# A two-layer block on eight cores: the scan behind the last pair's turn, and the small jobs of the attention loop in other places

**Profile.** One profiled execution on the slowest core, in us unless ns is written; L12 is line 12 of the kernel. 1 busy time (PEld: TensorE's weight loads), 2 busy tenths in 40 slices (PEclk: granted clock), 3 DMA queues, 4 the chain that ended last, 5 costly groups with the idle time before them and its releaser, 6 DMA issues.

```text
span 269.8 us, 4993 instructions; the slowest of 8 cores (263.2 to 269.8 us)
## 1 busy us (share of the span) xinstructions
PE 224.6 (83%) x1783; PEld 108.7 (40%) x1783; DVE 177.4 (66%) x450; ACT 150.3 (56%) x291; POOL 108.4 (40%) x174
## 2 busy tenths in 40 slices
PE   6299765886589999998996997199976988999994
PEld 6164332121132334242431323067356546655683
DVE  3987456624489999998999899900148234676642
ACT  4346456334578687879784686032732275655630
POOL 5157888999999970000000008910000003322430
PEclk9659999559999999999997999559999799999999
DMA  5932666640189830000000060000000000000000
GB/s 134 172 47 55 132 138 105 107 74 0 25 195 283 224 139 2 1 2 2 0 2 0 2 234 7 0 0 0 2 0 0 2 0 0 0 0 4 4 0 19
DMA packets 11926, 14.26 MB, mean 53 GB/s; under 512 B 2573, under 2 KB 10302, under 8 KB 11390
## 3 DMA queue, kind: packets, MB, share of 16 engines
q1 hardware_dynamic: 10546, 13.05, 21.0%
q10 hardware_dynamic: 1356, 0.90, 1.5%
HBM read 8.21 MB, written 0.40 MB: 32 GB/s over the span
## 4 chain that ended last, share of the span: by engine, by line
PE 64%; DVE 19%; ACT 9%; issue 4%; DMA 3%; SPq 0%; DVEq 0%; ACTq 0%
PE ps L1020 13%; DVE tile_max L1151 8%; PE ps L1008 7%; PE ps L884 6%; ACT probs L814 4%; DVE w_in L1221 4%; PE ps L1484 4%; PE ps L1457 3%; PE ps L988 3%; PE ps L880 3%; PE ps L1468 3%; DMA x_sb<-x_in 3%; PE ps L1432 2%; PE ps L972 2%; PE ps L913 2%
## 5 line engine op out<-in xcount | busy, mean ns | idle before, releaser
L814 ACT ACTIVATE probs<-ps 128x656 f32<-128x656 f32 x128 | 85.1, 718 | 45.2 <-PE ps L1008 44.7
L1151 DVE TENSOR_REDUCE tile_max<-ps 128x1 f32<-128x512 f32 x140 | 88.4, 685 | 18.1 <-PE ps L884 12.4
L1020 PE MATMUL ps<-probs,arena 128*9 128x328 f32 x512 | 50.7, 469 | 8.1 <-ACT probs L814 8.0
L1008 PE MATMUL ps<-qop,arena 64*128 64x328 bf16 x256 | 36.8, 320 | 9.5 <-DVE qop L1252 8.1
L1399 POOL TENSOR_TENSOR rot_x<-rot_x,rinv 128x408 f32<-128x408 f32 x16 | 13.9, 866 | 69.4 <-DVE rinv L1625 69.3
L685 POOL TENSOR_TENSOR partsK<-partsK,xqT 128x1024 f32<-128x1024 f32 x3 | 10.9, 3671 | 63.3 <-DMA partsK<-gate_rows 63.3
L884 PE MATMUL ps<-arena,qop 64*128 64x512 bf16 x128 | 26.1, 401 | 6.8 <-DVE tile_max L1151 3.7
L1008 PEld LDWEIGHTS ps<-qop,arena 64*128 64x128 bf16 x256 | 11.0, 95 | 38.5 <-ACT probs L814 18.9
L1555 ACT ACTIVATE rot_x<-rot_x,nmax 128x204 f32<-128x204 f32 x32 | 14.6, 457 | 13.2 <-DVE nmax L1619 13.2
L1020 PEld LDWEIGHTS ps<-probs,arena 128*9 128x9 f32 x512 | 7.8, 89 | 26.7 <-ACT probs L814 14.7
L1619 DVE CUSTOM_DVE_ANT_0 rot_x<-ps,masks 128x204 f32<-128x204 f32 x32 | 10.6, 368 | 5.9 <-PE ps L1457 4.8
(11 more groups left out here) (212 smaller groups left out, 392.8 us busy)
## 6 DMA issues: line engine op xcount, KB each, us to landing
arena<-partsK SPq DMA_DIRECT2D x42, 64.0 KB, 2.4
wqkv_sb<-wqkv_in SPq DMA_DIRECT2D x1, 1536.0 KB, 11.8
partsK<-gate_rows SPq DMA_DIRECT2D x1, 1536.0 KB, 8.5
w_in<-rot_x SPq DMA_DIRECT2D x2, 528.0 KB, 5.5
x_sb<-keep_in SPq DMA_DIRECT2D x1, 1056.0 KB, 12.0
x_sb<-x_in SPq DMA_DIRECT2D x4, 256.0 KB, 7.9
arena<-ones SPq DMA_DIRECT2D x2, 512.0 KB, 11.8
we_sb<-we_in SPq DMA_DIRECT2D x1, 512.0 KB
```

The lines of the kernel that those rows point to most:

```text
L814: act.activation(probs[:, e % NPROBS, :, :], exp_ps[e % 2], ACT.Exp, scale=SC0).then_inc(probs_ready, 1)
L1008: mm = pe.matmul(exp_ps[e % 2][:, g, :], kop[rows, p, P * kt:P * (kt + 1)], qop[rows, p, :], start=True, stop=True)
L1020: mm = pe.matmul(av_ps[32 * j:32 * j + SUM, :], vst[:, KPS * kk + i, 2 * p + g, :], probs[:, (2 * s + i) % NPROBS, g, :], start=(kk == 0), ...
L1151: dve.tensor_reduce(to, ring(j), AX.X, ALU.max).then_inc(ring_drained, 1)
```

**Starting point.**

- time, median of 3: 271.97 us (271.48 to 272.23)
- profiled execution: its own time: 271.56 us
- its span on the slowest core: 269.8 us (cores 263.2 to 269.8)
- busy: PE, DVE, ACT, POOL: 224.6, 177.4, 150.3, 108.4 us
- 85 to 99 us, busy PE, DVE, ACT; granted clock: 13.86, 13.34, 11.25 us; 1.00
- 170 to 178 us, busy PE, DVE, ACT; granted clock: 3.45, 4.81, 1.77 us; 0.50
- 178 to 192 us, busy PE, DVE, ACT; granted clock: 13.70, 0.88, 5.20 us; 0.81

**Task.**

```python
x = L0_attn_x                                  # (1, 2048, 128)
xn = _layernorm(x)
s = recurrence(xn, ...)                        # diagonal complex recurrence, 64 hidden states, y = C h + D x
g = _silu(attention16(xn) + moe_top2(xn))      # 16 heads of 8, full softmax; 8 experts, top 2 by softmax gate
x = x + s * g
xn = _layernorm(x)
s = sparse_attention(xn, w_qkv, w_out)         # 16 heads of 64, window 32, 64 global tokens
g = _silu(relu(xn @ W1 + b1) @ W2 + b2)
x = x + s * g
```

**Change tried.**

1. VectorE's scan for the recurrence, so far run when the last pair's maxima were joined, now comes after VectorE's copy for the last pair's turn.
2. The nine VectorE operations of the expert choice, so far one block at step 44, are now put one by one before nine maxima from step 34 on. The gate exponential moves from step 42 to 32, the logits from 40 to 30, combT from 47 to 40.
3. The five projections "u" move from steps 2, 3, 4, 5, 6 to 6, 9, 12, 15, 18.
4. The last pair has an order of its own. The moe and y jobs come one step earlier, and the first part of the layer's gating follows the last y on VectorE. ScalarE's exponential for it comes ahead of the last copy of attention sums.
5. At the first turn TensorE does four dummy matmuls before its wait and four after the turn.

```diff
+LAST_LOOP = "SSASSAO" + "SSA" * (SPP - 2)
-for _s, _job in [(2, ("u", -1, 0)), (3, ("u", 0, 0)), (4, ("u", 1, 0)), (5, ("u", 2, 0)), (6, ("u", 3, 0)),
-                 (40, ("logits", 0, 0)), (47, ("combT", 0, 0)),
-                 (NSTEP - 7, ("moe", 0, 0)), (NSTEP - 6, ("moe", 1, 0)), (NSTEP - 5, ("moe", 2, 0)),
-                 (NSTEP - 3, ("y", 0, 0)), (NSTEP - 2, ("y", 1, 0)), (NSTEP - 1, ("y", 2, 0))]:
+for _s, _job in [(6, ("u", -1, 0)), (9, ("u", 0, 0)), (12, ("u", 1, 0)), (15, ("u", 2, 0)), (18, ("u", 3, 0)),
+                 (30, ("logits", 0, 0)), (40, ("combT", 0, 0)),
+                 (NSTEP - 8, ("moe", 0, 0)), (NSTEP - 7, ("moe", 1, 0)), (NSTEP - 6, ("moe", 2, 0)),
+                 (NSTEP - 4, ("y", 0, 0)), (NSTEP - 3, ("y", 1, 0)), (NSTEP - 2, ("y", 2, 0))]:
...
-        for token in LOOP:
+        for token in LOOP if p < NP0 - 1 else LAST_LOOP:
...
-        GEXP_AT = 42
+        GEXP_AT = 32
+        CHOOSE_AT = 34
+        WARM = 4
...
                 elif what == "values":
+                    if n == NSTEP - 1:
+                        act.wait_ge(z_sum, 1)
+                        act.activation(ez[:, :, 0:EARLY], attn_sb[:, :, 0:EARLY], ACT.Exp, scale=-1.0).then_inc(z_exp, 1)
                     if n % SPP == SPP - 1:
                         drain_out(n // SPP)
...
-            act.wait_ge(z_sum, 1)
-            act.activation(ez[:, :, 0:EARLY], attn_sb[:, :, 0:EARLY], ACT.Exp, scale=-1.0).then_inc(z_exp, 1)
...
+            def keep_warm(n):
+                for _ in range(n):
+                    pe.matmul(ps[:, 4, :], ident_bf[:, :], partsK[:, 2, 0:CH], start=True, stop=True)
...
                 elif kind == "turn":
+                    if p == 0:
+                        keep_warm(WARM)
                     pe.wait_ge(joined, 2 * (p + 2))
...
                 mm.then_inc(ring_filled, 1)
+                if kind == "turn" and p == 0:
+                    keep_warm(WARM)
...
+            at_choice = LOOP_ORDER[LOOP_ORDER.index(("scores", KPS * CHOOSE_AT)):]
+            choices = [n for what, n in at_choice if what == "job" and JOBS[n][0] == "max"][:CHOICES + 1]
             for j, (kind, p, at) in enumerate(JOBS):
-                if j == GATES_BEFORE:
-                    choose_experts()
+                if j in choices:
+                    if choices.index(j) < CHOICES:
+                        choose_experts(choices.index(j))
+                    else:
+                        apply_choice()
...
                         join(p)
-                        if p == NP0 - 1:
-                            scan()
...
                 elif kind == "turn":
                     dve.tensor_copy(qop[0:SHIFT, p, 0:LEFT], ring(j)[0:SHIFT, 0:LEFT]).then_inc(ring_drained, 1)
+                    if p == NP0 - 1:
+                        scan()
...
                 elif kind == "y":
                     dve.tensor_copy(y_sb[:, p, :], ring(j)[:, 0:D]).then_inc(ring_drained, 1)
-                    dve.wait_ge(ring_drained, drains(j))
-                else:
-                    if p == NP0 - 1:
-                        dve.wait_ge(ring_drained, drains(job_index("moe", QT - 1)))
+                    if p == QT - 1:
+                        dve.wait_ge(ring_drained, drains(j))
                         z_part(slice(0, EARLY), 0)
                         dve.wait_ge(xres_loaded, 4 * 16)
                         x1_part(slice(0, EARLY), 0)
```

More of the change, by code:

```diff
@@ L477, in build @@
         DECAY_AT = 32
-        GEXP_AT = 42
-        GATES_BEFORE = next(n for what, n in LOOP_ORDER[LOOP_ORDER.index(("scores", KPS * 44)):] if what == "job")
+        GEXP_AT = 32
+        CHOOSE_AT = 34
         LEFT_AT = 6
         BUSY = [24, 0, 49]
+        WARM = 4
         def keep_busy(pe, n, b):
@@ L1154, in layer0_vector @@
             drain_max(0)
[L1156 to L1160, removed]
-                ins.then_inc(gate_steps, 1)
[L1162 to L1180, removed]
@@ new lines, in layer0_vector, with choose_experts @@
+            mine = gates[:, :, :].unsqueeze(3).broadcast_to([P, QT, NE, NE])
+            other = gates[:, :, :].unsqueeze(2).broadcast_to([P, QT, NE, NE])
+            flat_ties = ties[:, :, :, :].rearrange("p t e j -> p t (e j)")
+            def choose_experts(k):
+                if k == 0:
+                    dve.wait_ge(gexp_done, 1)
+                    ins = dve.tensor_reduce(gsum[:, :], gates[:, :, :], AX.X, ALU.add)
+                else:
+                    dve.wait_ge(gate_steps, k)
+                if k == 1:
+                    ins = dve.reciprocal(gmax[:, :], gsum[:, :])
+                elif k == 2:
+                    ins = dve.tensor_tensor(gates[:, :, :], gates[:, :, :], gmax[:, :].unsqueeze(2).broadcast_to([P, QT, NE]),
+                                            ALU.mult)
+                elif k == 3:
+                    ins = dve.tensor_tensor(beats[:, :, :, :], other, mine, ALU.is_gt)
+                elif k == 4:
+                    ins = dve.tensor_tensor(ties[:, :, :, :], other, mine, ALU.is_equal)
+                elif k == 5:
+                    dve.wait_ge(consts_made, 6)
+                    ins = dve.tensor_tensor(flat_ties, flat_ties,
+                                            lower[:, :, :].rearrange("p e j -> p (e j)").unsqueeze(1).broadcast_to([P, QT, NE * NE]),
+                                            ALU.mult)
+                elif k == 6:
+                    ins = dve.tensor_tensor(beats[:, :, :, :], beats[:, :, :, :], ties[:, :, :, :], ALU.add)
+                elif k == 7:
+                    ins = dve.tensor_reduce(logits[:, :, :], beats[:, :, :, :], AX.X, ALU.add)
+                ins.then_inc(gate_steps, 1)
@@ L1181, in choose_experts, with apply_choice @@
+            CHOICES = 8
+            def apply_choice():
+                dve.wait_ge(gate_steps, CHOICES)
                 dve.scalar_tensor_tensor(out=gates[:, :, :], in0=logits[:, :, :], scalar=2.0, in1=gates[:, :, :],
```

**Estimate beforehand.** The prediction took the loop over eight head pairs as bound by TensorE and VectorE, both nearly full; 6 + 2.5 + 8.5 + 2 = 19 us gained, less one or two for waits on y, gave 254 us, range 248.5 to 261.

**After the run.** Run time went down by 5.7%.

The changed kernel takes 256.15 us (median of 4, 256.02 to 256.68) against 271.73 us for the kernel before on the same chip: a ratio of 0.9431, with a 95% interval of 0.9406 to 0.9455. That is 15.6 us less. The forecast was 254 us with a range of 248.5 to 261.

The account below looks back on a forecast made before the run.

Parts of the forecast that it names:

- first term: First three head pairs: moved projections and dummies gain 13 us in the first, about 7 come back later; net 6 us.
- 8.5 us from scores that start near 166 instead of 174.5: Last pair: with the scan behind the copy and overlapping the pair, scores start near 166 instead of 174.5; 8.5 us gained.
- the y products wait until about 178.5 us for scan and back rotation: Last pair: y products wait until about 178.5, when four of eight steps are done, so little is given back.
- The 1 to 2 us set aside for such waits: Last pair: one or two us taken off the summed gain of 19 us for waits on y.
- 6 us net from the first three pairs (13 gained in the first, 7 given back): First pair falls from 31.5 to 17 to 19 us; four projections cost 1.1 to 2.2 us each in full pairs.
- 2.5 us from the spread choice: Pair from 132.9 to 151.9: spreading the expert choice stops TensorE idling into the slow clock; about 2.5 us gained.
- 2 us from the last pair's clock and the gating put forward: Last pair: expert products no longer at half clock, early gating ahead of the last output; 2 us gained.

**Why the prediction was right in sum and wrong in its first term.**

**The outcome and its main cause.** The kernel went from 271.7 to 256.2 us, and 12.8 of the 15.4 us by which the slowest cores' spans differ lie between the last pair's turn and layer 1 (43.4 against 30.7 us). Before, VectorE ran the recurrence's scan, 10.2 us, ahead of a copy that the last pair's scores need; TensorE idled 7.1 us for it and then ran at 1.2 GHz, with 3.78 us for an expert product that takes 2.05 us at 2.4 GHz. With only the scan put behind the copy, the scores started 1.9 us after the last turn instead of 8.9, and the kernel took 261.0 us against 270.9. This wait of TensorE and the slow clock behind it are the main cause.

**Forecast: 8.5 us from scores that start near 166 instead of 174.5.** Right in mechanism and nearly in size: the order of scan and copy alone is worth 9.9 us. Of these the earlier scores are about 7 us, and behind them the mean clock of the last stage is 0.95 to 1.00 instead of 0.84 to 0.88. In the whole change the scores start at 168.5 and not near 166, because an expert product, which has to be done anyway, now stands ahead of them. And the reason why the whole change gains this time is not only the order. With only the choice of experts made earlier, the scan in its old place shrank to 4.9 us, TensorE's wait to 1.66 us, and the kernel took 263.8 us. With the scan put back ahead of the copy in the changed kernel, the last stage took the same 30.6 us, as that expert product fills the time. So two parts of the change take away the same wait, each nearly alone, and their gains do not add: 9.9 and 7.1 us apart, 13.3 us together (272.3 to 259.05).

**Forecast: the y products wait until about 178.5 us for scan and back rotation.** Wrong, without harm. This carried the 10.2 us of the scan over from the old trace, where GpSimd's expert products ran beside it. After the change these products are done at 157.1 us, the scan ends at 170.7 and the back rotation at 172.8, while the first y product comes at 178.9 in its own order and waits for nothing. The 1 to 2 us set aside for such waits were not lost.

**Forecast: 6 us net from the first three pairs (13 gained in the first, 7 given back).** This is the step that failed. The projections' price in the full pairs was about right: the second and third pair together grew by 5.6 us, where 7 were forecast. The gain in the first pair was not: I expected 17 to 19 us by taking the projections out and holding the clock with dummy matmuls, and it took 28.6 us on the slowest core (31.5 before). Two things were missed.
- The clock fell in spite of the dummies. Where it held through the whole pair, on two of eight cores, the pair took 22.6 us; where it was at 0.60 in the mean, 28.6 us. Before, it was back by about 60 us; now it stayed at half until about 72. The metric is the slowest core, so a clock held on some cores is worth nothing. Nor would it have paid had it held on all: on a core at full clock throughout, the first three pairs took 55.1 us before (27.26, 13.76 and 14.09) and 55.7 after (22.63, 17.43 and 15.64).
- Even at full clock the first pair can't run like the later ones. In its order the values of a step follow directly on that step's own exponential, with no step between them, so TensorE waits for ScalarE in each, mostly 1.06 us. Timeline of a core that held its clock, kernel after:

```profile
54.17 1.32 ACT L816 ACTIVATE probs<-ps 128x656 f32<-128x656 f32 x2 [1.41 <-PE ps L1021]
55.55 0.75 PE L1033 MATMUL ps<-probs,arena 128*9 128x328 f32 x8 [1.06 <-ACT probs L816]
```

Net, the move lost 2.7 us on the slowest cores. With the projections put back to their old steps the changed kernel took 254.9 to 255.6 us, no slower; and with the dummies gone as well, 255.2 us.

**Forecast: 2.5 us from the spread choice.** Right in size: the fourth to sixth pair took 2.8 us less. It is a difference of two terms: the sixth pair took 4.5 us less, 14.4 instead of 19.0, and the fourth and fifth, which now hold part of the work, 1.8 us more. The slow clock was the smaller part of what the sixth pair took above 13.8 us before: on four of eight cores the clock had stayed at 1.00, and the pair took 17.9 us there.

**Forecast: 2 us from the last pair's clock and the gating put forward.** Too small. The last stage and layer 1 together gained 14.2 us, where 8.5 and 2 had been given. The term missed the start of layer 1. With the gating a step ahead, TensorE waits 0.92 us behind its last dummies, where it waited 2.22 us, and the clock holds (1.00 against 0.84 over the first 11 us of layer 1). The shorter wait does not explain the clock by itself: without the eight dummies at the first turn, and with the projections at their old steps, the same wait was followed by a dip on four of eight cores, and layer 1 took 61.0 us there instead of 59.4. Last pair's order and this start together are worth 3.8 us: the kernel with scan and choice alone took 259.05 us, and 255.24 us with that order added.

**How the sum came out 2 us too high.** By the spans of the slowest cores the first three pairs were 8.7 us worse than forecast (2.7 lost instead of 6 gained). Against that stand 3.7 us from the last stage and layer 1, the 1 to 2 us for waits that did not come, 1.2 us ahead of the first turn that the change does not touch, and 0.3 us from the choice. That the total lies so near is luck: a large miss was mostly covered by smaller ones of the other sign, and by a term that is chance.

**Open.** Why the clock held through the first pair on some cores and not on others is not shown, nor why it fell at the start of layer 1 on some cores and not on others behind the same wait. Not tried was the first pair with the lag of a step that the later pairs have.

**What to carry to other kernels.**

When two engines walk one order, look at what stands in front of the copy that others wait for, and at what runs beside it: a long operation can be moved behind the copy, or be made short by moving the neighbour engine's work away, and either may be enough. Gains of edits that shorten the same wait do not add, so take them apart in both directions, one part alone and all but one part. A small wait of TensorE costs its length and can cost the slow clock behind it, which the same wait brought on some cores and not on others. A change that holds the clock on some cores only is worth nothing where the slowest core counts; so read a stage on all cores, and compare cores with the same clock to see what the work alone costs.

**What the runs showed of the hardware.**

VectorE's scan and GpSimd's products hold each other up for whole operations in these rows. The scan's last piece, 64 columns, took 0.27 us alone and 2.36 us beside a product, about one product (2.37 us); and one product took 5.91 us behind the scan's first piece. From the GpSimd products by tile, kernel before and kernel after (ns min/median/max):

```profile
L685 POOL TENSOR_TENSOR partsK<-partsK,xqT x3: 2370/2733/5911, 163.0 to 171.2; 128x1024 f32<-128x1024 f32 x3
```

```profile
L687 POOL TENSOR_TENSOR partsK<-partsK,xqT x3: 2353/2365/2378, 150.1 to 154.7; 128x1024 f32<-128x1024 f32 x3
```

In sum the scan cost 10.2 us beside the products and 4.9 alone, and the products 10.9 us beside the scan and 7.0 beside VectorE's maxima, which read PSUM. The Trainium skill, page "SBUF — State Buffer", section "Who interferes with whom", says that a VectorE instruction with two SBUF inputs contends with a GpSimd instruction that reads SBUF, and that `tensor_reduce` never contends on trn2. The trace agrees on both counts: the scan reads two SBUF tensors and is slowed (10.2 against 4.9 us), and the maxima, with the products beside some of them, take 0.69 us in the mean as they did before.

Taking work out of the first pair went with a longer dip of the clock on the slowest cores. With the dummies in both kernels, its mean clock was 0.74 to 1.00 by core with the projections in it and 0.60 to 1.00 without them. On the core with the longest dip with them the half clock lasted 17 us; on the slowest core without them it lasted 24 us. The cause is not shown.

The same wait of TensorE did not always bring the same clock. At the start of layer 1, behind a wait of 0.91 us, the clock stayed at 1.00 on four cores in one execution of the changed kernel with the projections at their old steps and no dummies, and on the other four its mean over the next 11 us was 0.84.
